# Weighting, running sums and g rows of a two-layer graph kernel in one stage, with the weighing on GpSimd

## The chip, the cores and the metric

The kernel runs on one core of one Trainium2 chip. The metric is the device time of one execution in microseconds; the time of a version is the median of its runs. The profile is of one further execution, whose own time stands beside its span.

## The reference

N = 100,000 nodes with F = 128 features, E = 25,000 edges sorted by their target node `dst`. Two graph layers follow each other, each added to its input and normalized:

```python
# layer 0, attention with HEADS = 2, FOUT = 64
alpha = expe / denom[dst]                       # softmax over the edges of a target
msg = feat[src] * alpha[:, :, None]
out = segment_sum(msg, dst, num_segments=N)     # sum over the edges of a target
g = gamma * (x0 - mean) * rsqrt(var + 1e-5) + beta     # x0 = out + bias
x1 = layernorm(x + g)
# layer 1: messages of x1[src], x1[dst], weighted, segment mean, gated update, again a norm
```

For a node without incoming edges g is a constant row, so only rows of nodes that are targets need the work below.

## The kernel before

The 25,000 edges lie over EP = 125 partitions with EJ = 200 consecutive edges in each: edge number p * 200 + j is column block j of partition p. `edge_feat` holds 128 features of every edge (125 x 25,600 words); `alpha` two weights for each edge. The program is a series of blocks with a barrier of all engines between them:

- Setup, then a block (up to L1016) that gathers the rows of both ends of all edges, transforms them into `edge_feat`, and beside it finishes the first 48 chunks of 1024 nodes with the update that needs no edges.
- The softmax over edges (L1025 to L1108), on VectorE, ending with `alpha`.
- **Weighting and running sums** (L1113 to L1156). The features of all edges are viewed by feature (`by_feature`), so that one feature's 200 edges of a partition are a row with a step of 512 bytes. Eight groups of 16 features are multiplied by their head's weight: groups 0, 3 and 6 on VectorE, the five others on GpSimd (`weigh`, L1123, 3200 columns each). Then 128 scans of 200 columns (L1130) sum along the edges, starting anew where `same` is 0, that is at a new target. After the last scan a matmul (L1155) brings over the sum from earlier partitions for a target that spans a partition's edge, and L1149 copies it to `carry`.
- **g and x1 rows** (L1161 to L1235). EG = 50 steps of QT = 4 edges per partition. In a step VectorE first adds `carry` to the edges that belong to the partition's first target (L1199, four instructions, into `gbuf`), then takes statistics (L470) of the g rows of the step before and of the x1 rows three steps before, multiplies by gamma (L1211), computes the shifts (L522), adds beta (L1216), and adds g to the rows of x at the target nodes (L1219, `dbuf`). ScalarE takes ln and exp for the reciprocal roots (L494, L496) and applies scale and shift to eight tiles of 128 columns (L548). The sync queue loads `dbuf` from `xd_rows`, stores the g rows and stores the x1 rows; each such transfer is two DMAs, of 112 and of 13 partitions (L61). All buffers have U = 6 places; the rings of semaphores (`ring_in`, `ring_g`, `ring_out`) tell when a place is loaded or stored.
- The message layer (L1240 to L1371), which gathers g and x1 rows of the edges' nodes, and which has its own running sums: `add_message` (L1359) adds `same` times the row of the edge before to the row of this one, one instruction of 128 columns per edge, with four edges in a step and a wait for the one before.
- The update of the target nodes (from L1425), ending with indirect stores.

Only the last edge of a target in a partition carries the full sum of that partition. Rows that later stages read are those that `g_idx` and `x1_idx` name. A helper, `run_steps`, writes the first U steps out, loops over blocks of U steps, and writes the rest out; inside the loop addresses and semaphore counts come from registers.

Of the kernel before, what the change touches and what calls it, by code (L numbers as in the profile page):

```python
# [5 lines left out]
def gnn_resnorm_kernel(nc, x, src, dst, edge_weight, gat_w, attn_l, attn_r, gat_bias, gat_gamma, gat_beta,  # L6
# [45 lines left out]
    m_dram = nc.dram_tensor("m_rows", (E, F), f32, kind="Internal").ap()  # L52

# [13 lines left out]
    with ctx:  # L67
# [42 lines left out]
        carry = sb("carry", [EP, F])  # L110
        sc = [sb(f"sc{n}", [EP, EJ]) for n in range(6)]
# [136 lines left out]
        with nc.Block() as block:  # L248
# [67 lines left out]
            def _(dve):  # L316
# [114 lines left out]
        class Norm:  # L431
            def __init__(self, tag, parts, sets, factor=False):

                self.parts, self.sets, self.at, k = parts, sets, [], 0
                for _, tiles_, _, _ in sets:
                    self.at.append(k)
                    k += tiles_
                self.st, self.sm, self.ln = sb(f"{tag}_st", [128, 2, k, 3]), sb(f"{tag}_sm", [128, k]), \
                    sb(f"{tag}_ln", [128, k])
                self.r, self.nb = sb(f"{tag}_r", [128, 2, k]), sb(f"{tag}_nb", [128, 2, k])  # L440
                self.factors = sb(f"{tag}_factors", [128, 2, k]) if factor else None
                self.first_step = min(lag for _, _, lag, _ in sets)
                self.s_stats, self.s_rstd, self.s_shift, self.s_links, self.s_alinks = (
                    sem(f"{tag}_{n}") for n in ("stats", "rstd", "shift", "vchain", "achain"))
                self.s_done_v, self.s_done_a = ([sem(f"{tag}_normed_{e}{n}") for n in range(len(sets))] for e in "va")
# [94 lines left out]
            def act_apply(self, act, step, n, tiles_):  # L540
# [4 lines left out]
                xb, p, par = x_of(step.back(lag)), self.parts, step.ring(2)  # L545
                for t in tiles_:
                    at = self.at[n] + t
                    ins = nc.scalar.activation(xb[:, t, :], xb[:, t, :], ACT.Identity,  # L548
                                               scale=self.r[0:p, par, at:at + 1], bias=self.nb[0:p, par, at:at + 1])
# [563 lines left out]
        FC = 16  # L1113
        BY_VECTOR = (0, 3, 6)
        by_feature = edge_feat[0:EP, :].rearrange("p (j f) -> p f j", f=F)
        s_v, s_vd, s_f, s_cy = (sem(n) for n in ("weighted", "weighted_here", "summed", "carry_ready"))

        def weigh(eng, c):

            v = by_feature[:, c * FC:(c + 1) * FC, :]  # L1120
            head = c * FC // FO
            w = alpha[:, :].rearrange("p (j h) -> p h j", h=HEADS)[:, head:head + 1, :]
            return eng.tensor_tensor(v, v, w.to_broadcast([EP, FC, EJ]), ALU.mult)  # L1123

        def sum_runs(dve, s_done, c):

            with dve.Fori(0, FC // 4) as b:
                for u in range(4):
                    v = by_feature[:, bass.ds(b * 4 + (c * FC + u), 1), :].rearrange("p a j -> p (a j)")
                    nc.vector.tensor_tensor_scan(v, same[:, :], v, 0.0, ALU.mult, ALU.add).then_inc(s_done, 1)  # L1130

        with nc.Block() as block:
            @block.gpsimd
            def _(pool):
                for c in range(F // FC):
                    if c not in BY_VECTOR:
                        weigh(nc.gpsimd, c).then_inc(s_v, 1)

            @block.vector
            def _(dve):  # L1140
                for n, c in enumerate(BY_VECTOR):
                    weigh(nc.vector, c).then_inc(s_vd, 1)
# [5 lines left out]
                dve.wait_ge(s_cy, 1)  # L1148
                nc.vector.tensor_copy(carry[:, :], bank[0][0:EP, 0:F])  # L1149

            @block.tensor
            def _(pe):

                pe.wait_ge(s_f, F)
                nc.tensor.matmul(bank[0][0:EP, 0:F], carry_lhs[:, :], edge_feat[0:EP, (EJ - 1) * F:EJ * F], start=True,  # L1155
                                 stop=True).then_inc(s_cy, 1)  # L1156

        take = carve()  # L1161
        gbuf, dbuf = take(EP, U, QT * F), take(EP, U, QT * F)
        ring_g = Ring("g_stored", unit=32)
        s_tot, s_gain, s_gg, s_uu = (sem(n) for n in ("total", "gained", "g_ready", "u_ready"))

        norm5 = Norm("norm5", EP, [(lambda it: tiles(gbuf, it), QT, 1, EG), (lambda it: tiles(dbuf, it), QT, 3, EG)])

        with nc.Block() as block:
            @block.sync
            def _(sp):  # L1170
                def body(step):
                    it = step
                    if it.on(EG):
                        after(sp, ring_out.of(it), ring_out.before(it))
                        move_edges(sp, tiles(dbuf, it), edge_rows(xd_dram, it.n * QT, QT), ring_in.of(it))
                    it = step.back(2)
# [9 lines left out]
                ring_out.wait_all(sp, EG)  # L1186

            @block.vector
            def _(dve):
                V = nc.vector  # L1190

                def body(it):
                    done = it.back(2)
                    g, u = tiles(gbuf, done), tiles(dbuf, done)
                    if it.on(EG):
                        after(dve, ring_g.of(it), ring_g.before(it))
# [23 lines left out]
                run_steps(dve, body, EG + 3, EG)  # L1220

            @block.scalar
            def _(act):
                act.preload_act_table_set("natural_log_exp_and_others")

                def body(it):
                    if norm5.on(it):
                        norm5.act_rstd(act, it)
                    norm5.act_apply(act, it, 0, range(QT))
                    norm5.act_apply(act, it, 1, range(QT))  # L1230
                run_steps(act, body, EG + 3, EG)

        ring_in.end_phase(EG)
        ring_g.end_phase(EG)
        ring_out.end_phase(EG)  # L1235

# [318 lines left out]
```

## Time and profile before

| | us |
|---|---|
| median of 3 runs | 2608.79 (2600.51 to 2613.97) |
| profiled execution, its own time | 2604.31 |
| its span | 2602.7 |
| VectorE busy | 2161.4 (83%) |
| ScalarE busy | 1619.1 (62%) |
| TensorE busy | 1612.8 (62%) |
| GpSimd busy | 1607.5 (62%) |

Times in the rows are us from the span's start, unless marked ns. PE is TensorE's matmul, PEld its weight load, DVE is VectorE, ACT ScalarE, POOL GpSimd and SP the sync engine; a trailing q marks the engine's sequencer, which runs waits, register operations and the issue of transfers. L12 is line 12 of the kernel. Since the blocks are separated by barriers, a stage can be read by itself.

### The profile page before, as it was taken

Reading aid. Unit: us, or ns where it says so; the run is one execution under the profiler, and the core shown is the slowest. Engines: PE = TensorE matmul, PEld = TensorE weight load, DVE = VectorE, ACT = ScalarE, POOL = GpSimd, SP = SyncE. Lnnn points to the kernel's source line nnn. Section 1 sums busy time; section 2 is a strip of 40 time slices with the busy share of each in tenths; the row PEclk is TensorE's granted clock in tenths of the full one; section 3 lists DMA queues with packets and bytes.
Section 4 is the critical chain, followed back from the end, with each engine's and each line's share of the span. In section 5 each row is a group of like instructions: output and inputs, shape, how many; then the busy total and the mean of one; then the engine's idle time right before and its main releaser. Section 6 shows DMA issues by size and latency. Waiting matters only on the chain. (4 is left out here: it accounts for less than half of the span.)

```text
span 2602.7 us, 38117 instructions
## 1 busy us (share of the span) xinstructions
PE 1612.8 (62%) x7126; PEld 1292.5 (50%) x7126; DVE 2161.4 (83%) x5932; ACT 1619.1 (62%) x6733; POOL 1607.5 (62%) x1313
## 2 busy tenths in 40 slices
PE   0488789888888710000017778777777777477775
PEld 0376667676777610000015656555555556466664
DVE  5468777777777779999948999999999899798896
ACT  0377777777777700188846656666665666577775
POOL 0467776767777735000038878787787784288887
PEclk9997665656566655555556555557655555677776
DMA  7434444443443300055565666555555553343332
GB/s 170 130 112 130 130 129 125 126 126 125 130 127 121 100 13 0 26 165 168 166 173 123 158 159 156 141 148 156 145 155 143 153 151 87 99 111 107 105 108 57
DMA packets 188736, 322.35 MB, mean 124 GB/s; under 512 B 77963, under 2 KB 85609, under 8 KB 188081
## 3 DMA queue, kind: packets, MB, share of 16 engines
q1 hardware_dynamic: 101380, 231.98, 28.0%
q0 software_dynamic: 87200, 88.94, 16.8%
q14 instruction: 136, 1.11, 0.1%
q8 instruction: 20, 0.33, 0.1%
HBM read 167.73 MB, written 128.18 MB: 114 GB/s over the span
## 5 line engine op out<-in xcount | busy, mean ns | idle before, releaser
L845 POOL DMA_INDIRECT arena<-in_x,idx x400 | 572.4, 1431 | 153.4 <-issue 105.4
L639 PE MATMUL bank<-w_ut,arena 128*128 128x129 f32 (+1 forms) x1968 | 520.7, 411 | 0.0
L609 PE MATMUL bank<-ident,arena 128*128 128x128 f32 (+1 forms) x1184 | 271.4, 382 | 321.0 <-DVE arena L516 253.5
L639 PEld LDWEIGHTS bank<-w_ut,arena 128*128 128x128 f32 (+1 forms) x1968 | 406.0, 288 | 92.9 <-issue 84.2
L470 DVE BATCH_NORM_STATS2 norm_st<-arena 128x6 f32<-128x256 f32 (+1 forms) x1084 | 387.6, 418 | 36.7 <-DMA arena<-in_x 27.4
L548 ACT ACTIVATE arena<-arena,norm_nb,norm_r 128x128 f32<-128x128 f32 (+1 forms) x990 | 401.0, 481 | 15.3 <-DVE norm_nb L522 15.3
L625 ACT ACTIVATE arena<-bank 128x512 f32<-128x512 f32 (+1 forms) x296 | 169.9, 591 | 349.6 <-PE bank L609 333.5
L609 PEld LDWEIGHTS bank<-ident,arena 128*128 128x128 f32 (+1 forms) x1184 | 203.0, 200 | 345.5 <-DVE arena L516 253.8
L1299 POOL DMA_INDIRECT edge_feat<-x_rows,idx x200 | 304.9, 1524 | 61.0 <-issue 61.0
L1299 POOL DMA_INDIRECT edge_feat<-g_rows,idx x200 | 262.5, 1313 | 92.9 <-POOL idx L1293 47.5
L1526 POOL DMA_INDIRECT out_rows<-arena,idx x200 | 270.4, 1352 | 77.6 <-issue 72.7
L635 PE MATMUL bank<-bias_u,ones_bf 3*128 3x387 bf16 (+2 forms) x394 | 162.2, 412 | 202.3 <-DVE arena L678 139.6
L656 ACT ACTIVATE arena<-bank 128x128 bf16<-128x128 f32 (+1 forms) x984 | 263.7, 291 | 0.0
L772 POOL DMA_DIRECT2D arena<-in_x x50 | 51.1, 1022 | 319.2 <-DMA arena<-c_rows 319.0
L656 ACT ACTIVATION_READ_ACCUMULATOR arena<-bank 128x1 f32 (+1 forms) x984 | 219.3, 224 | 0.0
L678 DVE SCALAR_TENSOR_TENSOR arena<-bank,dense_scal,bc_ug 128x128 f32<-128x128 f32 x784 | 211.0, 342 | 0.0
L635 PEld LDWEIGHTS bank<-bias_u,ones_bf 3*128 3x128 bf16 (+1 forms) x394 | 43.1, 109 | 298.0 <-DVE arena L678 164.1
L859 DVE TENSOR_SCALAR_CACHE_REDUCE junk_d<-bank,src_f 125x200 bf16<-125x200 f32 x200 | 73.2, 423 | 123.7 <-PE bank L996 123.5
L719 DVE SCALAR_TENSOR_TENSOR arena<-arena 128x1024 f32<-128x1024 f32 (+1 forms) x148 | 154.8, 1046 | 16.5
L716 DVE TENSOR_TENSOR arena<-arena,bc_ubeta 128x1024 f32<-128x1024 f32 (+1 forms) x148 | 153.2, 1035 | 0.0
L609 PE MATMUL bank<-ident,edge_feat 125*128 125x125 f32 x400 | 97.2, 391 | 82.4 <-ACT edge_feat L625 74.1
L981 PE MATMUL bank<-w_gat,arena 128*125 128x130 f32 x400 | 145.6, 465 | 0.0
(240 smaller groups left out, 4151.3 us busy)
## 6 DMA issues: line engine op xcount, KB each, us to landing
out_rows<-arena SPq DMA_DIRECT2D x98, 512.0 KB
arena<-c_rows SPq DMA_DIRECT2D x50, 512.0 KB, 4.0
arena<-in_x POOLq DMA_DIRECT2D x50, 512.0 KB
arena<-in_x SPq DMA_DIRECT2D x48, 512.0 KB
xs_rows<-arena SPq DMA_DIRECT2D x50, 224.0 KB
xd_rows<-arena SPq DMA_DIRECT2D x50, 224.0 KB
arena<-xd_rows SPq DMA_DIRECT2D x50, 224.0 KB
g_rows<-arena SPq DMA_DIRECT2D x50, 224.0 KB
```

The costliest lines, as they stand in the source:

```text
L470: ins = V.bn_stats(pair.rearrange("p k s -> p (k s)"), x_of(step.back(lag))[:, t:t + 2, :].rearrange("p k f -> p f k"))
L548: ins = nc.scalar.activation(xb[:, t, :], xb[:, t, :], ACT.Identity, scale=self.r[0:p, par, at:at + 1], bias=self.nb[0:p, par, at:at + 1])
L609: ins = nc.tensor.transpose(bank[self.t_banks[g]][:, t * p:(t + 1) * p], rows[:, t, :], ident[0:p, 0:p])
L625: nc.scalar.activation(to, bank[self.t_banks[g]][:, 0:self.quad], ACT.Copy).then_inc(s["copied"], 1)
L635: nc.tensor.matmul(whole, ones_bf[0:3, 0:p], self.bias3[0:3, 0:len(tiles_) * self.width], start=True, stop=False)
L639: ins = nc.tensor.matmul(self.h(it, t, self.width), self.xt[par][:, t * p:(t + 1) * p], self.wx[:, 0:self.width], start=False, stop=last a ...
L656: ins = nc.scalar.activation(self.junk[0:p, t, :], self.h(it, t), ACT.Square, accum_out=self.q(self.SQ, it)[:, t:t + 1])
L678: ins = V.scalar_tensor_tensor(out=self.z_of(it)[:, t, :], in0=self.h(it, t), scalar=self.q(self.RS, it)[:, t:t + 1], in1=self.gain[0:self ...
L719: V.scalar_tensor_tensor(out=xb, in0=z, scalar=0.0, in1=xb, op0=ALU.max, op1=ALU.add)\
L845: nc.gpsimd.indirect_dma_start(out=rows2[:, p2, k * F:(k + 1) * F], out_offset=None, in_=x, in_offset=bass.IndirectOffsetOnAxis(ap=idx2[:, ...
L1299: nc.gpsimd.indirect_dma_start(out=rows[:, r3, (k % QT) * F:(k % QT + 1) * F], out_offset=None, in_=table, in_offset=bass.IndirectOffsetOn ...
L1526: nc.gpsimd.indirect_dma_start(out=out, out_offset=bass.IndirectOffsetOnAxis(ap=idx7[:, it.slot, k:k + 1], axis=0), in_=ubuf[:, it.slot, k ...
```

## The change

The block of weighting and running sums is gone. The block of g and x1 rows does its work step by step:

- GpSimd multiplies four edges per partition by their weights at a time: 50 instructions of 512 adjacent columns, in edge order, with the weights repeated along the 64 features of a head. It waits for nothing between them.
- VectorE forms running sums by rows, one instruction of 128 columns per edge, as the message layer does, into a new buffer `run5` of six places. The four instructions of a step stand between the others. A sum waits for the one before it.
- The sums of each step are also stored, to a new table `run_rows`.
- ScalarE's normalization reads `run5` and writes `gbuf`.
- `carry` isn't added to the rows any more. Instead one row of each partition (the last edge of the partition's first target, `fix_idx`) is repaired at the end: its running sum and its row of x are gathered, the sum from earlier partitions is added, both normalizations are done for it alone (`normf`), and two indirect stores put its g and x1 rows over those stored before. Three short instructions in setup compute `fix_idx`.

```diff
+                link(V.tensor_reduce(small[0:EP, 7:8], first[:, :], X, ALU.add))
+                link(V.scalar_tensor_tensor(out=small[0:EP, 15:16], in0=small[0:EP, 7:8], scalar=-1.0,
+                                            in1=sc[1][:, 0:1], op0=ALU.add, op1=ALU.add))
+                link(V.tensor_copy(fix_idx[:, :], small[0:EP, 15:16]))
...
-        with nc.Block() as block:
-            @block.gpsimd
-            def _(pool):
-                for c in range(F // FC):
-                    if c not in BY_VECTOR:
-                        weigh(nc.gpsimd, c).then_inc(s_v, 1)
-
-            @block.vector
-            def _(dve):
-                for n, c in enumerate(BY_VECTOR):
-                    weigh(nc.vector, c).then_inc(s_vd, 1)
-                    dve.wait_ge(s_vd, n + 1)
-                    sum_runs(dve, s_f, c)
-                    for other in range(c + 1, (BY_VECTOR + (F // FC,))[n + 1]):
-                        dve.wait_ge(s_v, other - n)
-                        sum_runs(dve, s_f, other)
...
+        norm5 = Norm("norm5", EP, [(lambda it: tiles(run5, it), QT, 1, EG), (lambda it: tiles(dbuf, it), QT, 3, EG)])
+
+        normf = Norm("normf", EP, [(lambda it: fix5, 2, 0, 2)])
...
+                    it = step.back(1)
+                    if it.on(EG):
+                        sp.wait_ge(s_run, QT * (it.n + 1))
+                        move_edges(sp, edge_rows(run_dram, it.n * QT, QT), tiles(run5, it), ring_run.of(it))
...
+            @block.gpsimd
+            def _(pool):
+                for n in range(EG):
+                    v = edge_feat[0:EP, n * QT * F:(n + 1) * QT * F].rearrange("p (k f) -> p k f", f=FO)
+                    w = alpha[:, n * QT * HEADS:(n + 1) * QT * HEADS].rearrange("p (k a) -> p k a", a=1)
+                    nc.gpsimd.tensor_tensor(v, v, w.to_broadcast([EP, QT * HEADS, FO]), ALU.mult).then_inc(s_wt, 1)
+                at = bass.IndirectOffsetOnAxis(ap=fix_idx[:, 0:1], axis=0)
+                nc.gpsimd.indirect_dma_start(out=fix5[:, 1, :], out_offset=None, in_=xd_dram, in_offset=at)\
+                    .then_inc(s_fix5, 16)
+                ring_run.wait_all(pool, EG)
+                pool.wait_ge(s_fix5, 16)
+                nc.gpsimd.indirect_dma_start(out=fix5[:, 0, :], out_offset=None, in_=run_dram, in_offset=at)\
+                    .then_inc(s_fix5, 16)
+                ring_g.wait_all(pool, EG)
+                pool.wait_ge(s_gg, EG + 1)
+                pool.wait_ge(s_fix5, 32)
+                nc.gpsimd.indirect_dma_start(out=g_dram, out_offset=at, in_=fix5[:, 0, :], in_offset=None,
+                                             bounds_check=E - 1, oob_is_err=False).then_inc(s_fix5, 16)
+                ring_out.wait_all(pool, EG)
+                pool.wait_ge(normf.s_done_v[0], 2)
+                nc.gpsimd.indirect_dma_start(out=x1_dram, out_offset=at, in_=fix5[:, 1, :], in_offset=None,
+                                             bounds_check=E - 1, oob_is_err=False).then_inc(s_fix5, 16)
+                pool.wait_ge(s_fix5, 64)
...
+                def sum_run(it, t):
+
+                    j = it.n * QT + t
+                    after(dve, s_run, j)
+                    here, v = tiles(run5, it)[:, t, :], edge_feat[0:EP, bass.ds(j * F, F)]
...
+                        ins = V.scalar_tensor_tensor(out=here, in0=last, scalar=same[:, bass.ds(j, 1)], in1=v,
+                                                     op0=ALU.mult, op1=ALU.add)
+                    ins.then_inc(s_run, 1)
...
-                        for t in range(QT):
-                            j = it.n * QT + t
-                            ins = V.scalar_tensor_tensor(out=tiles(gbuf, it)[:, t, :], in0=carry[:, :],
-                                                         scalar=first[:, bass.ds(j, 1)],
-                                                         in1=edge_feat[0:EP, bass.ds(j * F, F)], op0=ALU.mult, op1=ALU.add)
-                        ins.then_inc(s_tot, 1)
                     if it.back(1).on(EG):
-                        dve.wait_ge(s_tot, it.back(1).n + 1)
+                        dve.wait_ge(s_run, QT * (it.back(1).n + 1))
...
                         V.tensor_tensor(g, g, bcast(bc["gamma"], EP, QT), ALU.mult).then_inc(s_gain, 1)
+                    if it.on(EG):
+                        dve.wait_ge(s_wt, it.n + 1)
+                        after(dve, ring_run.of(it), ring_run.before(it))
+                        sum_run(it, 0)
                     if norm5.on(it):
                         norm5.dve_shift(dve, it)
                     if done.on(EG):
                         dve.wait_ge(s_gain, done.n + 1)
                         V.tensor_tensor(g, g, bcast(bc["beta"], EP, QT), ALU.add).then_inc(s_gg, 1)
+                    if it.on(EG):
+                        sum_run(it, 1)
+                    if done.on(EG):
                         dve.wait_ge(ring_in.of(done), ring_in.done(done))
                         dve.wait_ge(s_gg, done.n + 1)
                         V.tensor_tensor(u, u, g, ALU.add).then_inc(s_uu, 1)
+                    if it.on(EG):
+                        sum_run(it, 2)
+                        sum_run(it, 3)
...
+                dve.wait_ge(s_cy, 1)
+                dve.wait_ge(s_fix5, 32)
+                V.tensor_tensor(row, row, bank[0][0:EP, 0:F], ALU.add).then_inc(s_fixd, 1)
...
+                normf.dve_stats(dve, Item(0, 1))
+                normf.dve_shift(dve, Item(0, 1))
+                normf.dve_apply(dve, Item(0, 1), 0, range(1, 2))
```

## Rows read from the trace of the kernel before

**Rows 1.** Stretches: length, busy time (instructions) of each engine, TensorE clock, DMA share, GB/s

```profile
core 0: us, PE busy (x) PEld busy (x) DVE busy (x) ACT busy (x) POOL busy (x), PEclk, DMA share, GB/s
952.10:1092.00 139.90, 0.79 (x2) 0.49 (x2) 138.04 (x132) 0.00 (x0) 61.97 (x5) 0.50 0.00 0
1092.00:1328.80 236.80, 0.00 (x0) 0.00 (x0) 222.93 (x602) 187.20 (x505) 0.00 (x0) 0.50 0.55 162
```

**Rows 2.** Waits of the sync queue, 1092 to 1329: us in total, times, longest

```profile
SPq L1132 <- PEq L1132: 139.9, 1, 139.9
SPq L61 <- DVE arena L1216: 85.4, 50, 4.0
```

**Rows 3.** Instructions in order of time, weighting stage: start, us, engine, line, operation

```profile
952.19 17.89 DVE L1123 TENSOR_TENSOR edge_feat<-edge_feat,alpha 125x3200 f32<-125x3200 f32 x1 [0.53 <-PEq L1034]
962.99 17.73 POOL L1123 TENSOR_TENSOR edge_feat<-edge_feat,alpha 125x3200 f32<-125x3200 f32 x1
970.32 10.85 DVE L1130 TENSOR_TENSOR_SCAN edge_feat<-same,edge_feat 125x200 f32 x1 [0.24 <-DVE edge_feat L1123]
```

**Rows 4.** Lines L1123 and L1130, whole span: duration ns min/median/max, first and last start

```profile
L1123 POOL TENSOR_TENSOR edge_feat<-edge_feat,alpha x5: 10847/11188/17735, 952.2 to 1003.0; 125x3200 f32<-125x3200 f32 x5
L1123 DVE TENSOR_TENSOR edge_feat<-edge_feat,alpha x3: 7270/7303/17889, 952.2 to 1067.3; 125x3200 f32<-125x3200 f32 x3
L1130 DVE TENSOR_TENSOR_SCAN edge_feat<-same,edge_feat x128: 564/578/11224, 970.3 to 1090.1; 125x200 f32 x128
```

**Rows 5.** Stretches of the scans, with GpSimd busy and with it idle

```profile
970.40:1003.00 32.60, 0.00 (x0) 0.00 (x0) 32.60 (x3) 0.00 (x0) 32.60 (x4) 0.50 0.00 0
1043.70:1067.00 23.30, 0.00 (x0) 0.00 (x0) 23.30 (x48) 0.00 (x0) 0.00 (x0) 0.50 0.00 0
```

**Rows 6.** Instructions in order of time, one step of the g stage

```profile
1203.64 3.18 ACT L548 ACTIVATE arena<-arena,norm_nb,norm_r 125x128 f32<-125x128 f32 x8 [0.23 <-DVE norm_nb L522]
...
1289.77 0.67 DVE L1211 TENSOR_TENSOR arena<-arena,bc_gamma 125x512 f32<-125x512 f32 x1
1290.46 0.17 DVE L522 SCALAR_TENSOR_TENSOR norm_nb<-norm_st,norm_r 125x8 f32<-125x8 f32 x1
1290.55 0.68 DVE L1216 TENSOR_TENSOR arena<-arena,bc_beta 125x512 f32<-125x512 f32 x1
1291.33 0.69 DVE L1219 TENSOR_TENSOR arena<-arena 125x512 f32<-125x512 f32 x1
1291.94 1.13 DVE L1199 SCALAR_TENSOR_TENSOR arena<-carry,first,edge_feat 125x128 f32<-125x128 f32 x4
1292.99 1.41 DVE L470 BATCH_NORM_STATS2 norm_st<-arena 125x6 f32<-125x256 f32 x4
1294.32 0.67 DVE L1211 TENSOR_TENSOR arena<-arena,bc_gamma 125x512 f32<-125x512 f32 x1
```

**Rows 7.** Instructions in order of time, last two running sums of a message step

```profile
1502.15 0.35 DVE L1359 SCALAR_TENSOR_TENSOR edge_feat<-edge_feat,same 125x128 f32<-125x128 f32 x1
1502.70 0.35 DVE L1359 SCALAR_TENSOR_TENSOR edge_feat<-edge_feat,same 125x128 f32<-125x128 f32 x1 [0.19 <-DVE edge_feat L1359]
...
L1359 DVE SCALAR_TENSOR_TENSOR edge_feat<-edge_feat,same x199: 338/352/445, 1397.8 to 2234.5; 125x128 f32<-125x128 f32 x199
```

**Rows 8.** Group by line (busy us, mean ns), and GpSimd's index copy (ns min/median/max)

```profile
L1211 DVE TENSOR_TENSOR arena<-arena,bc_gamma 125x512 f32<-125x512 f32 x50 | 33.7, 675 | 0.0
...
L840 POOL COPY idx<-dst_i x50: 176/179/648, 89.8 to 893.1; 125x4 int32 x36, 125x4 int32<-125x4 int32 x14
```

**Rows 9.** Issues of the sync queue in one step; DMA rate in 40 slices, 1150 to 1250

```profile
1204.38 0.87 SPq L61 DMA_DIRECT2D g_rows<-arena  x2
1205.45 0.82 SPq L61 DMA_DIRECT2D x_rows<-arena  x2
1206.48 0.87 SPq L61 DMA_DIRECT2D arena<-xd_rows  x2
...
GB/s 207 138 227 134 215 129 179 171 136 184 123 207 138 222 138 211 133 180 173 134 183 125 208 138 230 130 211 129 182 172 135 184 124 209 138 224 138 214 126 181
```

**Rows 10.** Instructions in order of time, setup's wait for transfers

```profile
71.54 5.77 DVE L426 TENSOR_SCALAR edge_feat<-edge_feat,dst_f 125x6200 bf16<-125x6200 int32 x1 [5.18 <-DMA edge_feat<-in_src]
```

**Rows 11.** Instructions in order of time: end of the g stage, end of the kernel

```profile
1323.91 0.16 DVE L522 SCALAR_TENSOR_TENSOR norm_nb<-norm_st,norm_r 125x4 f32<-125x4 f32 x1 [0.60 <-ACT norm_r L496]
1324.11 1.65 ACT L548 ACTIVATE arena<-arena,norm_nb,norm_r 125x128 f32<-125x128 f32 x4 [0.23 <-DVE norm_nb L522]
1328.82 1.28 ACT L1375 ACT_TABLE_LOAD   x1 [3.07 <-PEq L1168]
...
2597.67 1.19 POOL L1526 DMA_INDIRECT out_rows<-arena,idx  x1 [0.30 <-issue]
```

More of the change, by code:

```diff
@@ L442, in __init__ @@
                 self.first_step = min(lag for _, _, lag, _ in sets)
-                self.s_stats, self.s_rstd, self.s_shift, self.s_links, self.s_alinks = (
-                    sem(f"{tag}_{n}") for n in ("stats", "rstd", "shift", "vchain", "achain"))
+                self.s_stats, self.s_rstd, self.s_shift, self.s_alinks = (
+                    sem(f"{tag}_{n}") for n in ("stats", "rstd", "shift", "achain"))
+                self.s_links = sem(f"{tag}_vchain") if factor else None
                 self.s_done_v, self.s_done_a = ([sem(f"{tag}_normed_{e}{n}") for n in range(len(sets))] for e in "va")
@@ L538, in dve_apply, with act_apply @@
                 ins.then_inc(self.s_done_v[n], 1)
-            def act_apply(self, act, step, n, tiles_):
+            def act_apply(self, act, step, n, tiles_, to_of=None):
                 x_of, _, lag, items = self.sets[n]
@@ L1161, in gnn_resnorm_kernel @@
         take = carve()
-        gbuf, dbuf = take(EP, U, QT * F), take(EP, U, QT * F)
+        gbuf, dbuf, run5 = (take(EP, U, QT * F) for _ in range(3))
+        fix5 = take(EP, 2, F)
         ring_g = Ring("g_stored", unit=32)
-        s_tot, s_gain, s_gg, s_uu = (sem(n) for n in ("total", "gained", "g_ready", "u_ready"))
-        norm5 = Norm("norm5", EP, [(lambda it: tiles(gbuf, it), QT, 1, EG), (lambda it: tiles(dbuf, it), QT, 3, EG)])
+        s_wt, s_run, s_cy, s_fix5, s_fixd = (sem(n) for n in (
+            "weighted", "run_summed", "carry_ready", "fix_rows_moved", "fix_row_step"))
@@ L1168, in gnn_resnorm_kernel @@
+        s_gain, s_gg, s_uu = (sem(n) for n in ("gained", "g_ready", "u_ready"))
+        ring_run = ring_fill
+        ring_run.unit = 32
+        norm5 = Norm("norm5", EP, [(lambda it: tiles(run5, it), QT, 1, EG), (lambda it: tiles(dbuf, it), QT, 3, EG)])
+        normf = Norm("normf", EP, [(lambda it: fix5, 2, 0, 2)])
         with nc.Block() as block:
@@ L1219, in body, with _ @@
                         V.tensor_tensor(u, u, g, ALU.add).then_inc(s_uu, 1)
+                    if it.on(EG):
+                        sum_run(it, 2)
+                        sum_run(it, 3)
                 run_steps(dve, body, EG + 3, EG)
+                row, old = fix5[:, 0, :], fix5[:, 1, :]
+                dve.wait_ge(s_cy, 1)
+                dve.wait_ge(s_fix5, 32)
+                V.tensor_tensor(row, row, bank[0][0:EP, 0:F], ALU.add).then_inc(s_fixd, 1)
+                dve.wait_ge(s_fixd, 1)
+                normf.dve_stats(dve, Item(0, 0))
+                normf.dve_shift(dve, Item(0, 0))
+                normf.dve_apply(dve, Item(0, 0), 0, range(0, 1))
+                dve.wait_ge(normf.s_done_v[0], 1)
+                V.tensor_tensor(row, row, bc["gamma"][0:EP, :], ALU.mult).then_inc(s_fixd, 1)
+                dve.wait_ge(s_fixd, 2)
+                V.tensor_tensor(row, row, bc["beta"][0:EP, :], ALU.add).then_inc(s_gg, 1)
+                dve.wait_ge(s_gg, EG + 1)
+                V.tensor_tensor(old, old, row, ALU.add).then_inc(s_fixd, 1)
+                dve.wait_ge(s_fixd, 3)
+                normf.dve_stats(dve, Item(0, 1))
+                normf.dve_shift(dve, Item(0, 1))
+                normf.dve_apply(dve, Item(0, 1), 0, range(1, 2))
+            @block.tensor
+            def _(pe):
+                pe.wait_ge(s_run, EJ)
+                nc.tensor.matmul(bank[0][0:EP, 0:F], carry_lhs[:, :], tiles(run5, Item((EG - 1) // U, (EG - 1) % U))[:, QT - 1, :],
+                                 start=True, stop=True).then_inc(s_cy, 1)
             @block.scalar
@@ L1228, in body @@
                         norm5.act_rstd(act, it)
-                    norm5.act_apply(act, it, 0, range(QT))
+                    g = it.back(1)
+                    if g.on(EG):
+                        after(act, ring_g.of(g), ring_g.before(g))
+                        norm5.act_apply(act, it, 0, range(QT), lambda at: tiles(gbuf, at))
                     norm5.act_apply(act, it, 1, range(QT))
                 run_steps(act, body, EG + 3, EG)
+                normf.act_rstd(act, Item(0, 0))
+                normf.act_rstd(act, Item(0, 1))
         ring_in.end_phase(EG)
```

35 lines of the change are left out of this document (11 added, 24 removed).

## The prediction

> **What bounds the kernel now.** I read the table of stretches first [rows 1]: the program runs stage after stage, with a barrier between them. Two neighbouring stretches hold everything that the change touches. The weighting and running-sum stage lasts 139.9 us, with VectorE busy for 138.04 us, GpSimd for 61.97 us and no DMA at all. The g and x1 stage lasts 236.8 us, with VectorE busy 222.93 us, ScalarE 187.20 us, GpSimd idle and the 16 DMA engines at 0.55. The sync queue's waits [rows 2] show the first stage as one wait of 139.9 us: nothing of the second starts before it ends. VectorE sets both.
>
> Inside the first stage the instructions in order of time show something odd [rows 3]. Both engines begin a 3200-column multiply at 952.2. The one on VectorE records 17.89 us, although the same form takes 7.27 to 7.30 us later, when GpSimd is still [rows 3, 4]. GpSimd's second multiply starts at 962.99 and records 17.73 us, not 10.85 us. Read together: GpSimd works 10.8 us, then VectorE 7.1 us (to 970.08), then GpSimd 10.6 us (to 980.7). The scan issued at 970.32 lasts 10.85 us where the usual one takes 0.578 us; in the 32.6 us from 970.4 VectorE is at only 3 instructions, in the 23.3 us from 1043.7, without GpSimd, at 48 [rows 4, 5]. So a two-input VectorE instruction and a GpSimd multiply exclude each other for the whole instruction, and the two engines take turns. Each of GpSimd's five multiplies costs VectorE some 10.4 us, 52 of the stage's 139.9 us.
>
> In the second stage one step of VectorE, first multiply to first multiply, takes 4.55 us [rows 6]: statistics 1.33 from start to start, gamma to shift 0.70, shift to beta 0.08, beta to the add into u 0.78, add to totals 0.61, four totals 1.05. No wait is in it. The fifty steps and their edges are the 236.8 us.
>
> **What the change takes away.** The whole first stage, with its barrier: -139.9 us [rows 2]. The three multiplies on VectorE, 128 scans and 200 totals with carry go. 200 running-sum instructions come in the place of the totals; 50 multiplies on GpSimd of 512 columns in the place of five of 3200.
>
> **VectorE's step without GpSimd.** The new step holds the same statistics, gamma, shift, beta and add, and four sums, each reading the last one's output. Their nearest rows are the same instruction of the message stage, L1359: 0.352 us, but 0.55 us from start to start where nothing stands between two of them, since the later waits for the earlier to end and then steps its registers [rows 7]. The old totals, which wait for nothing, follow at 0.26 us. Sum 0 goes in between gamma and shift (+0.26 less the 0.09 that shift waited for gamma = +0.17), sum 1 between beta and add (add waited for beta's end; 0.61 + 0.26 against 0.78 = +0.09). Sum 2 follows add at the old 0.61. Sum 3 waits for sum 2, and the next statistics for sum 3: I take 0.60 and 0.45 (the 0.55 of L1359, a little more for the extra register of the first and a little less for the second). The new step is 1.33 + 0.61 + 0.26 + 0.08 + 0.61 + 0.26 + 0.61 + 0.60 + 0.45 = 4.81, with the added waits 4.85 us: +0.30 x 50 = **+15 us** (bounds +0.20 and +0.45: 10 and 22). ScalarE does not become the bound: from shift it needs 3.18 us for eight applications [rows 6] and the shift comes 0.17 us later, so it has some 0.7 us left of 4.85. Its target is now another buffer, at no price.
>
> **The weighing on GpSimd.** Its 50 instructions have no wait between them, so GpSimd runs through all of them at the stage's start, and by rows 3 each can hold up one two-input VectorE instruction. The price p of one is not in the trace. Above it is bounded by the rate of rows 4: 10.85 us for 3200 columns, 3.39 ns each, 1.74 us for 512. Those columns lie 512 bytes apart; the same form costs VectorE 2.27 ns a column, and the contiguous gamma multiply 675 / 512 = 1.32 ns [rows 4, 8]. If GpSimd gains by the same share, p is 1.0 us. I take **p = 1.3 us**, between them and nearer the lower, as the new instruction reads and writes adjacent columns. The Trainium skill (GPSIMD Engine Reference, 3.1 Elementwise) states 4497 ns for a two-input add of 2048 columns on GpSimd; scaled, that would be 1.12 us for 512, the delay below 48 us, and the sum at the end 2534. No row before shows a multiply with adjacent columns there.
>
> Eight instructions of a VectorE step have two inputs (four sums, gamma, shift, beta, add); the four statistics have one. Taking turns, a step in this phase uses up eight GpSimd instructions in VectorE's waits and one beside the statistics. The first instruction comes before VectorE can start (+1.3 us), and some 6 are hidden by statistics or by waits for ScalarE. So 43 x 1.3 = **+56 us**, in the first six or seven steps, of some 15 us each (bounds: 40 x 1.0 = 40 and, if statistics wait too, 50 x 1.74 = 87). The Trainium skill (SBUF — State Buffer, section SBUF: two separate sides) calls the shared port pair an exclusive lock held for the whole instruction, and exempts VectorE instructions with one input outside a two-port mode; by it the statistics go on, and the last bound would be 43 x 1.74 = 75. No row before has statistics beside a GpSimd multiply.
>
> **Queues and DMA.** The sync queue gets one more pair of transfers a step, the running sums: about 0.85 us of issue beside 0.87 + 0.82 + 0.87 [rows 9], 3.4 us in a step of 4.85. It now waits 85.4 us in all for beta [rows 2], 1.7 us a step, which shrinks to 1.1 us. In front of it stands a wait for the last sum of the step before; behind it queue the g and x1 stores, whose buffers have six places. Bytes go from three to four times 250 KB a step: the mean of 162 GB/s becomes 1.02 MB / 4.85 us = 211 GB/s, and the share 0.55 x 4/3 x 4.55/4.85 = 0.69. Short slices already reach 230 GB/s [rows 9]. I charge nothing; the cover is the six places and that share.
>
> **Ends.** In setup three short VectorE instructions come in ahead of a wait of 5.18 us for a transfer [rows 10]: nothing. At the stage's end one edge row per partition is repaired: VectorE and ScalarE alternate through two normalizations, and two indirect stores follow. Today VectorE is done at 1324.1 and ScalarE at 1325.8, and the next stage starts at 1328.8 [rows 11]. The repair cannot get its rsqrt before ScalarE is free: from 1325.8 some ten dependent short instructions of 0.2 to 0.3 us with as much between, to 1329.8; then an indirect transfer of 1.2 us of issue, and at most 3.8 us until it has landed (the last one of the kernel ends at 2598.9, the span at 2602.7 [rows 11]): about 1334, **+5 us** (4 to 8). The gathers of the repair run earlier, under the last three steps.
>
> **Sum.** The profiled execution took 2604.3 us with a span of 2602.7. 2604.3 - 139.9 + 1.3 + 15 + 56 + 5 = 2541.7. The median of the three runs is 4.5 us above the profiled one: **2546 us**. With the low bounds: 2604.3 - 139.9 + 1.0 + 10 + 40 + 4 = 2519, with the high ones 2604.3 - 139.9 + 1.7 + 22 + 87 + 8 = 2583; on the median 2524 to 2588.
>
> **Rivals.** (a) No exclusion for short instructions: GpSimd's multiplies slip into gaps. Then only +1.3 + 15 + 5 remain: 2486, on the median 2490. Against it: every scan issued beside GpSimd paid in full [rows 5]. 8%.
> (b) Transfers become the bound. If 162 GB/s were what the stores and loads of this stage can get, a step would take 6.3 us; over the 44 steps after the GpSimd phase +64 us: 2606 or, on the median, 2610, within half a per cent of before. Against it are the 230 GB/s slices [rows 9]; for it, that one queue issues all and waits in order. 8%, with milder forms of it up to 2588 inside my forecast.
> (c) Slower: the cost of a GpSimd multiply is per instruction rather than per column. The saving of 139.9 - 1.3 - 15 - 5 = 118.6 us is used up at 118.6 / 43 = 2.8 us each. With 1.5 us of fixed cost on top of 1.74, p is 3.2 and the time 2604.3 - 139.9 + 3.2 + 15 + 5 + 43 x 3.2 = 2625 (median 2630). Against it: GpSimd's copies of four columns of indices take 0.18 us at the median [rows 8], so a fixed cost of microseconds is unlikely. 5%.
> The main course has the remaining 79%.
>
> **Range and chances.** Main course 2524 to 2588; toward (a) I go down to 2498, for a partly hidden GpSimd, and up to 2590. About half a per cent (13 us) is what a measurement of this kernel can tell from no change. Faster by more than that: main course and (a), 0.87; within it: (b), 0.08; slower: (c), 0.05.
>
> **What would show it.** The stretch from 952 to the next stage's table load: about 236.8 + 77 = 314 us, with GpSimd's 50 multiplies in its first 90 to 100 us, two-input VectorE instructions there lasting 1 to 2 us more than later, statistics as long as ever. After that a step of 4.85 us with L1359-like gaps at the last sum and at the statistics, and VectorE without waits for DMA; the DMA share near 0.7. GpSimd multiplies above 2.8 us, steps over 5.5 us with the sync queue waiting on stores, or VectorE undisturbed beside GpSimd would show (c), (b) or (a).

## The result, and the profile after

| | before | after |
|---|---|---|
| median, us | 2609.93 (4 runs) | 2509.76 (4 runs, 2504.32 to 2513.35) |
| ratio | | 0.9619, 95% interval 0.9586 to 0.9653 |
| span of the profiled execution, us | 2602.7 | 2511.7 |
| weighting stage + g stage, us | 139.9 + 236.8 = 376.7 | 277.8 |

The change saves 100 us, against 62.6 us forecast. The forecast of 2546 us was 36 us too slow. The measured time lies inside the range of 2498 to 2590 us, but below the 2524 to 2588 of the main course: it falls in the part that was kept for a GpSimd whose work is partly hidden. The two stages account for the gain: 376.7 - 277.8 = 98.9 us. Elsewhere the two profiled executions differ by +12.5 us ahead of the stage and -4.6 us behind it; in the kernels below, whose code ahead of it is the same, it starts anywhere from 952.5 to 964.6, so that part belongs to no edit. I therefore compare stage lengths. In the changed kernels a stage is taken between the two table loads of ScalarE at its start and at the start of the next; in the kernel before, the two stages are taken together from 952.1 to 1328.8 us.

The stretches of the changed kernel, which answer to [rows 1] (length, busy time with instruction count of each engine, TensorE clock, DMA share, GB/s): the phase with GpSimd at work, a long stretch of steps without it, and the whole stage.

```profile
964.57:1022.19 57.62, 0.00 (x0) 0.00 (x0) 55.28 (x70) 20.39 (x53) 57.59 (x50) 0.50 0.33 98
1026.82:1212.20 185.38, 0.00 (x0) 0.00 (x0) 175.79 (x477) 146.23 (x397) 0.00 (x0) 0.50 0.73 219
964.57:1242.38 277.81, 0.79 (x2) 0.49 (x2) 256.05 (x612) 188.21 (x509) 63.35 (x54) 0.50 0.62 185
```

GpSimd is busy in all of the first 57.6 us and then only with the repair. DMA runs at 219 GB/s in the long stretch and at 185 over the whole stage; before it was 168 in such a stretch (1126 to 1300 us) and 162 over the stage.

One step of the phase in order of time (start, us, engine, line), which answers to [rows 3, 6]; L1198 is the running sum, L1213 gamma, L529 the shift, L1222 beta, L1228 the add into u.

```profile
1012.73 1.42 DVE L477 BATCH_NORM_STATS2 norm_st<-arena 125x6 f32<-125x256 f32 x4 [0.19 <-DVE arena L1198]
1014.07 0.92 DVE L1213 TENSOR_TENSOR arena<-arena,bc_gamma 125x512 f32<-125x512 f32 x1
1014.91 1.12 DVE L1198 SCALAR_TENSOR_TENSOR arena<-arena,same,edge_feat 125x128 f32<-125x128 f32 x1
1015.96 1.00 DVE L529 SCALAR_TENSOR_TENSOR norm_nb<-norm_st,norm_r 125x8 f32<-125x8 f32 x1
1016.88 0.68 DVE L1222 TENSOR_TENSOR arena<-arena,bc_beta 125x512 f32<-125x512 f32 x1
1017.48 1.13 DVE L1198 SCALAR_TENSOR_TENSOR arena<-arena,same,edge_feat 125x128 f32<-125x128 f32 x1
1018.53 1.53 DVE L1228 TENSOR_TENSOR arena<-arena 125x512 f32<-125x512 f32 x1
1019.98 1.13 DVE L1198 SCALAR_TENSOR_TENSOR arena<-arena,same,edge_feat 125x128 f32<-125x128 f32 x1
1021.27 0.88 DVE L1198 SCALAR_TENSOR_TENSOR arena<-arena,same,edge_feat 125x128 f32<-125x128 f32 x1 [0.17 <-DVE arena L1198]
```

The next statistics start at 1022.19: a step of 9.46 us. The sums record 1.12 instead of 0.35 us, the shift 1.00 instead of 0.16, the add 1.53 instead of 0.68, while the four statistics last 1.42 us as always. Not every instruction with two inputs waits: beta lasts 0.68 us as it does without GpSimd, and gamma 0.92 instead of 0.67. Beta starts right behind the shift, as a multiply ends, and here it is GpSimd's next multiply that lasts longer, 1.56 us instead of 1.04:

```profile
1016.90 1.56 POOL L1166 TENSOR_TENSOR edge_feat<-edge_feat,alpha 125x512 f32<-125x512 f32 x1
```

A later step, without GpSimd:

```profile
1149.82 0.67 DVE L1213 TENSOR_TENSOR arena<-arena,bc_gamma 125x512 f32<-125x512 f32 x1
1150.42 0.34 DVE L1198 SCALAR_TENSOR_TENSOR arena<-arena,same,edge_feat 125x128 f32<-125x128 f32 x1
1150.68 0.16 DVE L529 SCALAR_TENSOR_TENSOR norm_nb<-norm_st,norm_r 125x8 f32<-125x8 f32 x1
1150.76 0.68 DVE L1222 TENSOR_TENSOR arena<-arena,bc_beta 125x512 f32<-125x512 f32 x1
1151.36 0.34 DVE L1198 SCALAR_TENSOR_TENSOR arena<-arena,same,edge_feat 125x128 f32<-125x128 f32 x1
1151.62 0.68 DVE L1228 TENSOR_TENSOR arena<-arena 125x512 f32<-125x512 f32 x1
1152.22 0.34 DVE L1198 SCALAR_TENSOR_TENSOR arena<-arena,same,edge_feat 125x128 f32<-125x128 f32 x1
1152.73 0.35 DVE L1198 SCALAR_TENSOR_TENSOR arena<-arena,same,edge_feat 125x128 f32<-125x128 f32 x1 [0.17 <-DVE arena L1198]
1153.12 1.42 DVE L477 BATCH_NORM_STATS2 norm_st<-arena 125x6 f32<-125x256 f32 x4
1154.46 0.67 DVE L1213 TENSOR_TENSOR arena<-arena,bc_gamma 125x512 f32<-125x512 f32 x1
```

From gamma to gamma it takes 4.64 us, against 4.55 before [rows 6]; sum 3 follows sum 2 at 0.51 us and the statistics follow at 0.39. GpSimd's multiplies (ns min/median/max; first and last start), and the end of the stage, which answer to [rows 4, 11]:

```profile
L1166 POOL TENSOR_TENSOR edge_feat<-edge_feat,alpha x50: 1036/1086/1564, 964.6 to 1022.0; 125x512 f32<-125x512 f32 x50
...
1231.82 0.17 DVE L529 SCALAR_TENSOR_TENSOR norm_nb<-norm_st,norm_r 125x4 f32<-125x4 f32 x1 [0.60 <-ACT norm_r L503]
1238.28 1.22 POOL L1181 DMA_INDIRECT x_rows<-arena,fix_idx  x1 [0.56 <-issue]
1242.38 1.28 ACT L1419 ACT_TABLE_LOAD   x1 [5.71 <-PEq L1136]
```

From the end of the last regular shift (1231.99) to the next stage are 10.4 us, against 1328.82 - 1324.07 = 4.75 before: the repair costs 5.6 us.

### The profile page after: what moved, and what is told of

It reads as the page before. It is cut to its first block and busy times, and to the rows that moved or that the text cites. A ratio compares the mean times of both kernels' runs of the same rounds, so it can differ in the third digit from the quotient of the medians.

```text
span 2511.7 us, 38317 instructions
## 1 busy us (share of the span) xinstructions
PE 1614.2 (64%) x7126; PEld 1295.1 (52%) x7126; DVE 2055.4 (82%) x5813; ACT 1619.7 (64%) x6737; POOL 1616.2 (64%) x1362
## 5 line engine op out<-in xcount | busy, mean ns | idle before, releaser
L853 POOL DMA_INDIRECT arena<-in_x,idx x400 | 582.0, 1455 | 153.4 <-issue 106.0
L1343 POOL DMA_INDIRECT edge_feat<-x_rows,idx x200 | 297.0, 1485 | 61.0 <-issue 61.0
L617 PE MATMUL bank<-ident,arena 128*128 128x128 f32 (+1 forms) x1184 | 261.5, 372 | 107.2 <-ACT arena L633 49.8
L617 PEld LDWEIGHTS bank<-ident,arena 128*128 128x128 f32 (+1 forms) x1184 | 197.0, 196 | 129.9 <-ACT arena L633 67.9
```

What stands on the lines that cost most here:

```text
L617: ins = nc.tensor.transpose(bank[self.t_banks[g]][:, t * p:(t + 1) * p], rows[:, t, :], ident[0:p, 0:p])
L853: nc.gpsimd.indirect_dma_start(out=rows2[:, p2, k * F:(k + 1) * F], out_offset=None, in_=x, in_offset=bass.IndirectOffsetOnAxis(ap=idx2[:, ...
L1343: nc.gpsimd.indirect_dma_start(out=rows[:, r3, (k % QT) * F:(k % QT + 1) * F], out_offset=None, in_=table, in_offset=bass.IndirectOffsetOn ...
```

## The experiments

Stage lengths first; ratios are to the kernel before. The changed kernel has 277.8 us, 2509.76 us and 0.9619.

| kernel | stage, us | median, us | ratio (95% interval) |
|---|---|---|---|
| GpSimd's multiplies left out | 246.2 | 2479.82 | 0.9511 (0.9492 to 0.9529) |
| multiplies released at the statistics | 248.6 | 2484.39 | 0.9523 (0.9505 to 0.9540) |
| multiplies released at beta | 290.1 | 2520.14 | 0.9657 (0.9638 to 0.9675) |
| weighing on VectorE | 264.0 | 2495.44 | 0.9573 (0.9551 to 0.9596) |
| 25 multiplies of 1024 columns | 282.5 | 2515.68 | 0.9644 (0.9604 to 0.9685) |
| no store of running sums | 277.6 | 2511.07 | 0.9632 (0.9588 to 0.9675) |
| released at the statistics, no repair | 243.1 | 2477.75 | 0.9498 (0.9458 to 0.9538) |
| before, all weighting on VectorE | 124.7 (weighting stage; 139.9) | 2594.84 | 0.9957 (0.9926 to 0.9987) |

**1. What does the weighing on GpSimd cost in all?**

```diff
-                for n in range(EG):
-                    ...
-                    nc.gpsimd.tensor_tensor(v, v, w.to_broadcast([EP, QT * HEADS, FO]), ALU.mult).then_inc(s_wt, 1)
...
-                        dve.wait_ge(s_wt, it.n + 1)
```

> The fused stage with GpSimd's 50 multiplies and VectorE's wait for them left out (the rows are not weighted). It measures what the weighing on GpSimd costs as a whole. The fused stage takes 277.8 us with it. Theory A (two-input VectorE instructions are held up by GpSimd's multiplies, about 0.8 us each, at most eight in a step of 9.5 us, and nothing else costs much): the stage falls by some 31 us to 247 us, every step taking 4.64 us; time about 2479 us, ratio 0.950. Theory B (my forecast's sizes: 56 us of delay, a step of 4.85 us): 221 us plus nothing, which the steady step of 4.64 us in the changed kernel already speaks against. Theory C (the delay is hidden, and the 31 us are a cost of filling the longer pipeline): no change, 278 us, 2510 us.

The stage fell from 277.8 to 246.2 us. So the weighing costs 31.6 us, the 1.6 us that VectorE waits for the first multiply included. All of it lies in the phase: counted from the stage's start, the first gamma comes at 11.2 us with the multiplies (975.79 - 964.57) and at 4.7 without (964.33 - 959.60), the sixth at 59.0 (1023.53) and at 27.5 (987.11). The five steps between them cost 5.0 us more each, and from the sixth gamma on both kernels take the same steps. Groups by line of this kernel (busy us, mean ns), and then the same groups of the changed kernel:

```profile
L1194 DVE SCALAR_TENSOR_TENSOR arena<-arena,same,edge_feat 125x128 f32<-125x128 f32 x199 | 68.9, 346 | 7.4 <-DVE arena L1194 7.0
L1223 DVE TENSOR_TENSOR arena<-arena 125x512 f32<-125x512 f32 x50 | 34.1, 683 | 0.2
L529 DVE SCALAR_TENSOR_TENSOR norm_nb<-norm_st,norm_r 125x8 f32<-125x8 f32 x48 | 7.6, 158 | 0.0
```

```profile
L1198 DVE SCALAR_TENSOR_TENSOR arena<-arena,same,edge_feat 125x128 f32<-125x128 f32 x199 | 88.1, 443 | 7.4 <-DVE arena L1198 7.0
L477 DVE BATCH_NORM_STATS2 norm_st<-arena 125x6 f32<-125x256 f32 x200 | 71.3, 418 | 3.6 <-DVE arena L1198 2.1
L1228 DVE TENSOR_TENSOR arena<-arena 125x512 f32<-125x512 f32 x50 | 38.5, 769 | 0.2
L529 DVE SCALAR_TENSOR_TENSOR norm_nb<-norm_st,norm_r 125x8 f32<-125x8 f32 x48 | 11.0, 230 | 0.0
```

Sums + 19.2, add + 4.4 and shift + 3.4 make 27.0 of the 31.6 us. The rest of the fused stage, 246.2 us, is 236.8 + 5.6 of repair + 3.8 for all of the new steps.

**2. and 3. The same work, released at two places of the step.**

```diff
                 for n in range(EG):
+                    if n > 1:                             # 2: the sum that releases the statistics
+                        pool.wait_ge(s_run, QT * (n - 1))
...
+                    if n > 2:                             # 3: the end of gamma
+                        pool.wait_ge(s_gain, n - 2)
```

> Each GpSimd multiply is released by the last running sum of the step before the one before it is needed, which is also what releases VectorE's four statistics instructions (1.33 us, one input each) in that step. A multiply takes 1.09 us. Theory A (only two-input instructions are held up, statistics are exempt): the multiply runs wholly beside the statistics and costs nothing; stage about 248 us, steps of 4.64 us, statistics still 1.42 us for four; time about 2480 us, ratio 0.950. Theory D (GpSimd's multiplies hold up any VectorE instruction): statistics take 0.8 to 1.1 us longer in each of the 48 steps; stage 277 to 300 us, time 2510 to 2530 us, ratio 0.96 to 0.97.

> The same pacing, one multiply a step, but released when VectorE's gamma multiply has ended, so that it runs beside sum, shift and beta, which have two inputs. Theory A: in each of 48 steps one or two of these wait for about 0.8 us; stage 248 + 38 = 286 us, time about 2518 us, ratio 0.965, slower than the same pacing at the statistics by 38 us. Theory D (any instruction is held up alike): the same time as with the release at the statistics. Theory C (nothing is held up once GpSimd is paced): 248 us in both.

Groups by line of the kernel with the release at the statistics, and one place in order of time:

```profile
L477 DVE BATCH_NORM_STATS2 norm_st<-arena 125x6 f32<-125x256 f32 x200 | 71.5, 419 | 3.7 <-DVE arena L1200 2.1
L1168 POOL TENSOR_TENSOR edge_feat<-edge_feat,alpha 125x512 f32<-125x512 f32 x50 | 52.1, 1043 | 214.1 <-DVE arena L1200 169.2 <-POOLq L1042 44.9
L529 DVE SCALAR_TENSOR_TENSOR norm_nb<-norm_st,norm_r 125x8 f32<-125x8 f32 x48 | 7.6, 159 | 0.0
...
1101.08 1.43 DVE L477 BATCH_NORM_STATS2 norm_st<-arena 125x6 f32<-125x256 f32 x4
1101.13 1.04 POOL L1168 TENSOR_TENSOR edge_feat<-edge_feat,alpha 125x512 f32<-125x512 f32 x1 [3.86 <-DVE arena L1200]
1102.43 0.67 DVE L1215 TENSOR_TENSOR arena<-arena,bc_gamma 125x512 f32<-125x512 f32 x1
```

And with the release at the end of gamma:

```profile
L477 DVE BATCH_NORM_STATS2 norm_st<-arena 125x6 f32<-125x256 f32 x200 | 71.3, 418 | 3.7 <-DVE arena L1200 2.1
L529 DVE SCALAR_TENSOR_TENSOR norm_nb<-norm_st,norm_r 125x8 f32<-125x8 f32 x48 | 48.1, 1001 | 0.0
...
1099.98 1.12 POOL L1168 TENSOR_TENSOR edge_feat<-edge_feat,alpha 125x512 f32<-125x512 f32 x1 [4.39 <-DVE arena L1215]
1100.08 1.04 DVE L529 SCALAR_TENSOR_TENSOR norm_nb<-norm_st,norm_r 125x8 f32<-125x8 f32 x1
```

The 50 multiplies keep GpSimd busy for 52.1 us with the one release and 55.5 us with the other, yet beside the statistics they cost VectorE 2.4 us in all (248.6 against 246.2; 1.9 of it stands before the first gamma), and beside the shift 43.9 us (290.1). Where they fall on the shift, each of its 48 instances rises from 159 to 1001 ns: 48 x 0.842 = 40.4 of the 41.5 us between the two. That settles two questions at once. A shift of 8 columns, with two inputs, waits for the rest of the multiply; the statistics, with one input, do not. The theory that any VectorE instruction is held up falls with the second kernel, and the one that pacing alone removes the cost falls with the third.

That one input is enough to be exempt is not shown. The first running sum of the stage is a plain copy with one input. In the changed kernel it starts (965.67) just behind GpSimd's second multiply (965.60); in the kernel of experiment 1 there is no multiply. Its rows of the two (busy us, mean ns):

```profile
L1195 DVE COPY arena<-edge_feat 125x128 f32<-125x128 f32 x1 | 1.0, 1048 | 1.6 <-POOL edge_feat L1166 1.6
...
L1191 DVE COPY arena<-edge_feat 125x128 f32<-125x128 f32 x1 | 0.2, 226 | 0.5 <-PEq L1042 0.5
```

It lasts 1.05 us against 0.23, and 1.91 us behind the multiplies of 1024 columns in experiment 5: this copy is held up like an instruction with two inputs. What sets it apart from the statistics was not tried. The second kernel is also the fastest full version: 25 us under the changed kernel, with intervals apart.

**4. Is GpSimd's help worth having as the change uses it?**

GpSimd's loop is left out here, and VectorE weights the columns of the first step ahead of its loop.

```diff
                     if it.on(EG):
                         sum_run(it, 2)
+                        if it.back(-1).on(EG):
+                            weigh_here(it.n + 1)      # V.tensor_tensor on 512 columns, counts s_wt
                         sum_run(it, 3)
```

> The weighing of 512 columns is done on VectorE, for the next step, between the third and the fourth running sum, where a wait of 0.17 us stands now; GpSimd does none of it. An instruction of this size with two inputs takes 0.69 us (0.61 from start to start), less the wait that it covers (0.51 from sum to sum becomes 0.61 + 0.26): +0.36 us a step, +18 us. Theory A: stage 247 + 18 + 1 = 266 us, time about 2498 us, ratio 0.957: faster than the changed kernel by 12 us, since its GpSimd costs VectorE more than the work itself would. The rival (GpSimd's help is worth something, as moving 0.69 us a step away from the engine that sets the end should be): stage 290 us or more, slower than the changed kernel's 277.8 us.

```profile
1102.92 0.34 DVE L1201 SCALAR_TENSOR_TENSOR arena<-arena,same,edge_feat 125x128 f32<-125x128 f32 x1
1103.19 0.68 DVE L1188 TENSOR_TENSOR edge_feat<-edge_feat,alpha  x1
1103.79 0.34 DVE L1201 SCALAR_TENSOR_TENSOR arena<-arena,same,edge_feat 125x128 f32<-125x128 f32 x1
```

264.0 us where 266 were expected. Doing the work itself costs VectorE 17.8 us, since the multiply fills the place where sum 3 waited; having GpSimd do it unpaced costs 31.6 us.

**5. By the column or by the instruction?** GpSimd weights eight edges per partition at a time.

```diff
-                for n in range(EG):
+                for n in range(EG // 2):
...
-                        dve.wait_ge(s_wt, it.n + 1)
+                        dve.wait_ge(s_wt, it.uses(2) + 1)
```

> The changed kernel with 25 multiplies of 1024 columns on GpSimd in the place of 50 of 512, again without waits between them. Theory A (turns are taken by whole instructions; GpSimd's price is by the column, about 2.1 us each): every two-input VectorE instruction in the phase waits for about 1.8 us, and the statistics (1.33 us) hide less than one multiply; the phase lasts some 55 us again but only three VectorE steps of 17 to 18 us pass in it in the place of six: delay about 40 us against 30, stage about 289 us, time 2521 us, ratio 0.967. Rival (the delay is what GpSimd is busy in all, whatever the pieces): the same 278 us and 2510 us. Rival (the price is by the instruction, 1.05 us each): phase 29 us, stage about 265 us, 2497 us.

```profile
988.41 1.98 DVE L1198 SCALAR_TENSOR_TENSOR arena<-arena,same,edge_feat 125x128 f32<-125x128 f32 x1
990.32 1.86 DVE L529 SCALAR_TENSOR_TENSOR norm_nb<-norm_st,norm_r 125x8 f32<-125x8 f32 x1
992.10 0.68 DVE L1222 TENSOR_TENSOR arena<-arena,bc_beta 125x512 f32<-125x512 f32 x1
992.70 1.98 DVE L1198 SCALAR_TENSOR_TENSOR arena<-arena,same,edge_feat 125x128 f32<-125x128 f32 x1
...
L1166 POOL TENSOR_TENSOR edge_feat<-edge_feat,alpha x25: 1894/1944/2422, 952.5 to 1000.6; 125x1024 f32<-125x1024 f32 x25
```

A sum now records 1.98 us where it was 1.12: its wait grows with the GpSimd instruction. The stage grew by 4.7 us, to 282.5; I had expected 11. The direction is that of turns by whole instructions, and by the traces, one for each kernel, both rivals miss (no change, and 13 us less). But by the medians alone this kernel can't be told from the changed one, as the intervals overlap. I had the price of 1024 columns too high (2.1 us; two sums follow each other at 1.9).

**6. Was the trace of before read rightly?**

```diff
-        BY_VECTOR = (0, 3, 6)
+        BY_VECTOR = tuple(range(8))
```

> The kernel before the change, with all eight groups of features weighted on VectorE and none on GpSimd. If a GpSimd multiply and a two-input VectorE instruction exclude each other for the whole instruction, as I read the trace of before: 8 x 7.30 for the multiplies, 128 x 0.49 for the scans and 3 us around them, 125 us in the place of 139.9; 15 us faster, ratio 0.994. If GpSimd's help is real and the long records have another cause: five more multiplies of 7.3 us, 139.9 + 36 = 176 us, ratio 1.014.

The sync queue's wait (us, times, longest), which answers to [rows 2], and the two lines of [rows 4]:

```profile
SPq L1132 <- PEq L1132: 124.7, 1, 124.7
...
L1123 DVE TENSOR_TENSOR edge_feat<-edge_feat,alpha x8: 7259/7276/7297, 960.2 to 1068.0; 125x3200 f32<-125x3200 f32 x8
L1130 DVE TENSOR_TENSOR_SCAN edge_feat<-same,edge_feat x128: 571/583/602, 967.8 to 1082.9; 125x200 f32 x128
```

124.7 us, 0.3 from the sum. No record of 10 or 17 us is left. In the kernel before, taking five of eight groups to GpSimd had made the stage 15.2 us longer: it saved VectorE 36 us of multiplies (five of 7.3), so that some 52 us must have been lost, which is what the prediction had read from the long records. The median fell by 9.5 us, or 0.4% (95% interval 0.1 to 0.7%), so it is the stage that carries this reading.

**7. Do transfers hold anything up?** The store of the running sums and all waits on it are left out, and the repair gathers its row from another table.

```diff
-                        sp.wait_ge(s_run, QT * (it.n + 1))
-                        move_edges(sp, edge_rows(run_dram, it.n * QT, QT), tiles(run5, it), ring_run.of(it))
```

> The changed kernel without the store of the running sums to their table (the repair then gathers its row from another table, so the repaired rows are not the right ones). It takes away the fourth transfer of 250 KB in a step. If the transfers stay covered, as I priced them: nothing changes, stage 278 us, 2510 us. If transfers or the sync queue set part of the step: steps fall below 4.64 us toward the sum of VectorE's instructions, up to 5 us in all for the few steps in which the statistics now wait 0.3 us for the last sum.

277.6 against 277.8 us. The DMA rate of the steady steps fell from 219 to 164 GB/s and their length stayed at 4.68 us, the loop's branch included.

```profile
1026.00:1200.00 174.00, 0.00 (x0) 0.00 (x0) 164.65 (x447) 137.76 (x374) 0.00 (x0) 0.50 0.55 164
```

**8. The repair by itself**, taken out of the second kernel (all of `normf`, the four indirect transfers and the carry matmul are left out).

> The kernel with multiplies released at the statistics, with the repair at the stage's end left out: no gathers, no carry matmul, no second normalization, no indirect stores (so the rows of targets that span two partitions are not repaired). It measures the repair alone. From VectorE's last shift to the next stage's start it is 4.75 us before the change and 10.4 us after it: the stage falls by 5.6 us to about 242 us, and the time by 5 to 6 us, 2479 us, ratio 0.950. If the gathers or the stores cost anything beside the loop as well, it falls by more.

243.1 against 248.6 us: 5.5 us, what the trace's end shows (5.6), so nothing of the repair lies on the loop. The medians differ by 6.6 us.

## Why the prediction was right, and where it was off

**What bounds the stages** held before the change, and after it for the long stretch of steps without GpSimd. In the first 57.6 us of the new stage VectorE and GpSimd take turns, and GpSimd too is busy throughout (57.59 us). **The removal of 139.9 us** held. **Exclusion** between two-input VectorE instructions and GpSimd's multiplies, read from four records of the trace of before, held, and experiment 6 confirmed it in the kernel before and 2 and 3 in the changed one; the statistics are exempt, which no row of before could show. For the statistics the rule of the Trainium skill (SBUF — State Buffer, section SBUF: two separate sides) agrees: a VectorE instruction with one input, outside a two-port mode, takes no lock. The copy that waited has one input as well; the rule would fit it if it ran in such a mode, which no run here shows. The section also has the one that comes second wait out the other's whole instruction. By the spacing of the starts that is not so strict here, and the measurement decides: beside sums of 0.35 us (0.26 from start to start) the multiplies start 1.05 us apart, against 1.00 beside statistics alone (1013.40 to 1014.40), so that such a sum delays GpSimd by 0.05 us.

**The size of the delay failed**: forecast 56 + 1.3 us, measured 31.6. Three factors of the term 43 x 1.3 were too large.
- The price of one multiply: I took 1.3 us; alone it takes 1.04 (1043 ns in experiment 2), at the low end of my bounds. The estimate scaled to 512 columns from the figure of the Trainium skill (GPSIMD Engine Reference, 3.1 Elementwise) was 1.12 us, and nearer.
- What one turn costs VectorE: I charged the whole multiply on top of VectorE's own time. In the phase a sum and what follows it start 1.05 us apart, where it was 0.26: the sum costs 0.79 us, not 1.05. A short VectorE instruction goes through without lengthening GpSimd's round of 1.05 us, so that its own 0.26 us are part of the round and not added to it. For the add of 0.68 us the round becomes 1.45 (1018.53 to 1019.98, 0.60 by itself), + 0.85.
- How many VectorE instructions are held up: I charged a whole turn for 43 of the 50 multiplies, all eight two-input instructions of a step. In the step shown five of them (three sums, shift, add) cost 0.78 to 0.85 us more from their start to the next, the last sum 0.53 and gamma 0.24, and beta nothing: 4.8 us, for about eight multiplies.

With p = 1.04 my count would have given 45 + 1; with 0.8 us a turn it gives 34 + 1; the rest, some 4 us, is the third point. Rival (a), that short instructions slip into gaps, had a part of this right and was wrong as a whole: with the measured sizes it needed a stage of about 248 us (246.2 and the first multiply's wait), and it was 277.8. That the measured time fell inside the range is owed to what was added below the main course for a partly hidden GpSimd; the low bounds of the sum gave 2524 us.

**VectorE's step** was forecast 0.30 us longer and is 0.09 longer, 0.10 with the loop's branch (4.68 against 4.58 over six blocks): about + 4 us in all and not + 15. My chain had the right places; sum 3 came at 0.51 (I took 0.60), the statistics at 0.39 (0.45), and the 0.04 I added for waits isn't there. Where the added waits' register work went was not looked at; it does not show in the step.

**The end** was forecast at + 5 and measured + 5.6. **Queues and DMA** at nothing: nothing (experiment 7), with 219 GB/s where I had worked out 211 for a longer step. Setup can't be told from the scatter of what lies ahead of the stage.

Added up: 25.7 of delay + 11 of steps - 0.6 of the end = 36 us of stage, the distance of the forecast from the median.

## What to carry to other kernels

Work moved from a bounding VectorE to GpSimd isn't free because GpSimd is idle: most multiplies there held up a two-input VectorE instruction, by some 0.8 us of their 1.04, and unpaced they cost more (31.6 us) than doing the work on VectorE (17.8 us). Released by the semaphore that also starts the batch-norm statistics, which last longer than a multiply, they cost 2.4 us. Try the instruction that is to stand beside GpSimd before you rely on it: the statistics did not wait, a one-input copy did. In a trace, look for VectorE records that are far longer than others of their form while GpSimd computes.

## What the runs showed of the hardware that I had not expected

- A GpSimd multiply took 3.39 ns a column with 3200 columns 512 bytes apart (10.85 us) and 2.04 with 512 adjacent ones (1.04 us). VectorE's forms differ by a similar share (2.27 and 1.32 ns), which was the low case of my forecast. The forms differ in length as well as in step, and no run varied the step alone.
- The turn-taking is not strictly one after the other: a VectorE instruction of 0.35 us beside back-to-back multiplies left GpSimd's round at 1.05 us, one of 0.68 us stretched it by 0.40. And the wait goes both ways: a multiply that meets beta lasts 1.56 us instead of 1.04. Which part of a GpSimd instruction leaves room was not tried.
- The wait falls on the instruction whatever its size: a shift of 8 columns took 1.00 us in the place of 0.16.
- One input does not exempt an instruction: a copy of 128 columns took 1.05 us in the place of 0.23, while four statistics kept their 1.42 us.
